# Relation layers of a graph network: a pair's four gathers follow two signals of TensorE, where sixteen followed one

## The chip, the cores and the metric

One core of a Trainium2 chip runs the whole program. Times are device microseconds (us) from the start to the end of one execution; the time of a kernel is the median of its runs. The engines are named as in the profile: PE is TensorE (its weight loads are PEld), DVE is VectorE, ACT is ScalarE, POOL is GpSimd, SP is SyncE, which here only starts transfers.

## The reference, cut to what matters

A graph has 3125 nodes, 103,125 directed edges sorted by their target node, and 16 relations. First comes a four-layer graph convolution, which the change does not touch. Then three relation layers follow, and these are the place of the change:

```python
seg = tgt * R + edge_type                    # R = 16 relations
msg = x[src]                                 # one row of 128 numbers per edge
agg = segment_sum(msg, seg, N * R).reshape(N, R, d)
cnt = segment_sum(ones, seg, N * R).reshape(N, R, 1)
agg = agg / clip(cnt, 1.0, None)             # mean per node and relation
out = einsum('nrd,rdo->no', agg, W_r) + x @ root_r + bias_r
x = relu(out)                                # not after the last layer
```

So each layer fetches one row of x per edge, adds the rows up per node and relation, divides by the counts, and multiplies each relation's mean by that relation's 128x128 matrix.

## The kernel before, in words

All of it is in `relations`. The edges lie in 808 tiles of 128. Four tiles (GT = 4) make a **group**, two groups make a **pair**; there are 101 pairs per layer. A group's edges end in a window of 20 neighbouring nodes, so its sums are a matrix of 128 features by 320 columns (16 relations x 20 nodes).

A row of x is kept as two 16-bit halves, high and low, 512 bytes together (`pair_0` to `pair_2` in memory, and `t.pairs` on the core). The two groups of a pair get their rows in two ways:

- The **gathered** group takes them with four indirect transfers of POOL (L1840), one per tile: 128 rows of 512 bytes each, into `t.msg[:, j]`, where j is the pair's number within a turn. Each transfer raises `s_got[j]` by 16. There are 8 such slots.
- The **filled** group takes them from the copy on the core: PE multiplies 28 short selection matrices with `t.pairs` (`fill`, L1890 to L1906; the matrices come by a transfer `pull` that SP starts), and ACT copies the result from PSUM to `t.smsg` (`take`, L2022 to L2031). The last matmul of a fill raises `s_ga`. SP waits for it before it starts the next `pull` into the same slot (L1788), ACT before it copies.

For each pair PE then runs in this order: `fill` of the **next** pair, `sums_gathered` (8 matmuls, L1916), `sums_filled` (14 matmuls, L1927), and after every fourth pair `apply` (32 matmuls with the relation matrices, L1936). `sums_gathered` waits for all four transfers of its pair. The last matmul of either sum raises `s_mm`; the semaphore starts at MM0 = 4, so after the gathered sum of pair j it stands at MM0 + 2j + 1, counted within the layer. DVE makes the one-hot matrices (L2080, L2084), scales the sums by the inverse counts (`mean`, L2090) and adds what `apply` gives to the nodes (L2117).

Eight pairs are a **turn**, the body of a hardware loop that runs 12 times per layer; five pairs are left at the end. Four pairs are a half-turn. The list of rows to fetch for a half-turn is written by ACT (`pick`, L1987 to L1991) when the same half of the turn before has been summed, and raises `s_pk`. In the kernel before this is the only thing that POOL waits for: then it issues the 16 gathers of four pairs one after another (L1837 to L1844). `held` (L202) is a wait followed by one increment of a semaphore that nobody reads.

Of the kernel before, what the change touches and what calls it, by code (L numbers as in the profile page):

```python
# [28 lines left out]
PAIRS = EDGE_TILES // GT // 2  # L29
# [172 lines left out]
def held(eng, sem, value, passed):  # L202

    eng.wait_ge(sem, value)
    eng.sem_inc(passed)
# [1476 lines left out]
NG = EDGE_TILES // GT  # L1682
KEYS = REL * WIN
BATCH = 8
HALF = BATCH // 2
TURN = 2 * BATCH
TP = TURN // 2
TURNS = NG // TURN
REST = NG - TURNS * TURN
RP = REST // 2  # L1690
# [5 lines left out]
MM0, EV0, AD0 = 4, 2, TURN  # L1696
PICKS = 6 * (TURNS + 1)
# [30 lines left out]
def relations(p, t):  # L1728
# [10 lines left out]
    s_pk, s_oh, s_mm, s_ev, s_ot, s_ad = (p.sem(n) for n in ("picked", "onehots", "sums", "means", "outputs", "added"))  # L1739
    s_ga, s_gv = p.sem("slots_filled"), p.sem("slots_taken")  # L1740
    s_tr, s_ht, s_hi, s_lo, s_so = (p.sem(n) for n in ("turned", "columns", "high", "rows_ready", "stored"))
    s_rt, s_rv, s_ab, s_bd, s_sc = (p.sem(n) for n in ("root", "root_added", "absolute", "bounds", "scales"))
    passed = p.sem("passed")
# [85 lines left out]
    @block.gpsimd  # L1829
    def _(e):  # L1830
        e.iota(t.iota, [[1, KEYS]], base=0, channel_multiplier=0,
               allow_small_or_imprecise_dtypes=True).then_inc(s_io, 1)
        e.wait_ge(s_io, 1)
        e.memset(t.smsg[64:128, :, SLOT_TILES - 1], 0.0).then_inc(s_io, 1)

        def gathers(l, ready, pairs):
            held(e, s_pk, ready, passed)  # L1837
            for j in pairs:
                for k in range(GT):
                    e.indirect_dma_start(  # L1840
                        out=t.msg[:, j, k].rearrange("p h f -> p (h f)"), out_offset=None,
                        in_=d[f"pair_{l}"].rearrange("n h f -> n (h f)"),
                        in_offset=bass.IndirectOffsetOnAxis(ap=t.pick[:, j * GT + k:j * GT + k + 1], axis=0)
                    ).then_inc(s_got[j], 16)  # L1844

        for l in range(3):
            if l:
                e.wait_ge(s_so, l * 7 * 16)
            with e.Fori(0, TURNS) as i:
                gathers(l, i * 6 + (l * PICKS + 1), range(0, HALF))  # L1850
                gathers(l, i * 6 + (l * PICKS + 4), range(HALF, TP))
            gathers(l, l * PICKS + 6 * TURNS + 1, range(0, HALF))
            gathers(l, l * PICKS + 6 * TURNS + 4, range(HALF, RP))

    @block.tensor
    def _(e):
# [416 lines left out]
```

## Time and profile before

| | us |
|---|---|
| median of 3 runs | 4810.56 |
| lowest, highest | 4801.87, 4812.13 |
| profiled execution, its own time | 4811.02 |
| span of the profiled execution, first to last instruction | 4809.3 |
| PE busy in that span | 3183.9 (66%) |
| POOL busy | 1209.1 (25%), 1157.1 of it in the 1212 gathers |
| mean granted clock of PE | 0.795 |

The profiled execution is like the timed ones: it lies 0.46 us over their median. The three relation layers fill the span from about 1664 us on. In the rows further down, a timeline line is: start, duration, engine, line, operation, how many of them were merged, and in brackets how long the engine stood idle before it and what ended that idle time. "issue" means that nothing which the profile shows was waited for. A granted clock of 1.00 is 2.4 GHz, 0.50 is 1.2 GHz.

### The profile page before, as it was taken

What the parts mean: (1) busy time and instruction counts of PE and PEld (TensorE: products, weight loads), DVE (VectorE), ACT (ScalarE), POOL (GpSimd) and SP (SyncE); (2) the same over time, 40 slices, a digit from 0 to 9 for tenths busy, and PEclk for the clock granted to TensorE, in tenths of its full rate; (3) what the DMA queues carried; (4) which work ended last, traced back from release to release, by engine and by line L of the source; (5) the groups of instructions that cost most, each with busy time, mean ns of one, the idle gap of its engine ahead of it and who ended that gap; (6) DMA issues with size and microseconds to landing.
All of it is one profiled execution on the core that took longest, in us unless ns stands there. A gap on an engine that the chain in (4) does not pass through costs nothing.

```text
span 4809.3 us, 79407 instructions
## 1 busy us (share of the span) xinstructions
PE 3183.9 (66%) x25480; PEld 1951.1 (41%) x25481; DVE 2229.0 (46%) x7967; ACT 1309.7 (27%) x3058; POOL 1209.1 (25%) x1251
## 2 busy tenths in 40 slices
PE   2217666677989656666767666666666567676767
PEld 1203333344555434443434444434344434343444
DVE  6758888855533233343434333333343334343434
ACT  0227777732221111111212211112121212121211
POOL 1020000000000133333343333333433343434342
PEclk8558889888999877777877777777777777787777
DMA  0010000011101422222222322222222322222222
GB/s 18 4 45 36 34 34 36 36 44 44 42 20 52 130 71 82 82 81 80 83 80 82 87 83 82 81 80 82 81 81 69 101 80 82 80 82 81 79 82 59
DMA packets 164627, 320.92 MB, mean 67 GB/s; under 512 B 33105, under 2 KB 127676, under 8 KB 154924
## 3 DMA queue, kind: packets, MB, share of 16 engines
q1 hardware_dynamic: 123532, 231.88, 15.5%
q0 software_dynamic: 40992, 87.70, 6.8%
q8 instruction: 60, 0.98, 0.1%
q14 instruction: 43, 0.35, 0.0%
HBM read 274.51 MB, written 44.96 MB: 66 GB/s over the span
## 4 chain that ended last, share of the span: by engine, by line
PE 31%; another core or an unknown queue 17%; issue 12%; ACT 4%; DVE 2%; ACTq 0%; DMA 0%; SPq 0%; DVEq 0%
PE psum L1927 10%; PE psum L1916 7%; PE psum L1936 6%; PE psum L1897 5%; ACT arena L2028 3%; PE psum L1905 2%; DVE arena L2090 1%; ACT arena L2030 1%; PE psum L1874 0%; DVE arena L2084 0%; PE psum L1975 0%; DVE arena L2117 0%; DVE arena L2080 0%; DMA arena<-in_gbase 0%
## 5 line engine op out<-in xcount | busy, mean ns | idle before, releaser
L1840 POOL DMA_INDIRECT arena<-pair,arena x1212 | 1157.1, 955 | 1963.2 <-ACT arena L1991 1525.7
L2028 ACT ACTIVATE arena<-psum 128x512 f16<-128x512 f32 x909 | 477.3, 598 | 2413.3 <-PE psum L1905 766.3
L1927 PE MATMUL psum<-arena 128*128 128x320 f16 x4242 | 801.8, 329 | 456.3 <-issue 456.1
L2090 DVE SCALAR_TENSOR_TENSOR arena<-psum,arena,work 128x320 f32<-128x320 f32 x606 | 325.8, 547 | 1397.5 <-remote 780.3
L1927 PEld LDWEIGHTS psum<-arena 128*128 128x128 f16 x4242 | 440.5, 104 | 771.5 <-issue 588.5
L1916 PE MATMUL psum<-arena 128*128 128x320 f16 x2424 | 483.8, 341 | 136.8 <-issue 122.3
L1897 PE MATMUL psum<-arena 128*32 128x256 f16 x7272 | 343.9, 307 | 289.7 <-ACT arena L2030 161.6
L1090 PE MATMUL psum<-arena,h 128*128 128x512 f16 x1750 | 486.7, 384 | 23.8 <-ACT work L1144 15.5
L2084 DVE TENSOR_SCALAR arena<-arena 128x320 f16<-128x320 f16 x2121 | 483.1, 298 | 0.0
L1936 PE MATMUL psum<-arena 128*128 128x160 f32 (+1 forms) x2496 | 359.1, 302 | 50.5 <-DVE arena L2090 50.5
L1091 PE MATMUL psum<-arena,h 128*128 128x128 f16 x1750 | 386.5, 221 | 0.0
L1916 PEld LDWEIGHTS psum<-arena 128*128 128x128 f16 x2424 | 232.5, 106 | 366.4 <-issue 255.5
L1936 PEld LDWEIGHTS psum<-arena 128*128 128x128 f32 x2496 | 340.6, 191 | 76.5 <-DVE arena L2090 76.5
L1897 PEld LDWEIGHTS psum<-arena 128*32 128x32 f16 x7272 | 191.4, 104 | 438.0 <-ACT arena L2030 202.1
L2117 DVE TENSOR_TENSOR arena<-arena,psum 128x20 f32 x606 | 106.4, 176 | 458.0 <-PE psum L1936 375.1
L2080 DVE TENSOR_SCALAR arena<-arena 128x320 f16<-128x320 f16 x1212 | 289.6, 301 | 44.8 <-ACT arena L1987 19.0
L950 POOL DMA_DIRECT2D h<-h x13 | 11.3, 876 | 1133.9 <-issue 673.7
L1090 PEld LDWEIGHTS psum<-arena,h 128*128 128x128 f16 x1750 | 172.9, 99 | 235.2 <-issue 26.3
L878 PE MATMUL psum<-h,work 128*128 128x512 f16 (+1 forms) x404 | 136.9, 428 | 196.4 <-DVE work L760 196.4
L1905 PE MATMUL psum<-arena 128*32 x909 | 186.6, 310 | 80.7 <-issue 80.5
L820 ACT ACTIVATE work<-h 128x128 f16<-128x128 f16 x707 | 216.5, 395 | 0.1
L869 PE MATMUL psum<-h,work 128*128 128x500 f16 x408 | 105.7, 406 | 116.8 <-ACT work L824 116.8
(260 smaller groups left out, 3211.8 us busy)
## 6 DMA issues: line engine op xcount, KB each, us to landing
work<-winv SPq DMA_DIRECT2D x75, 1280.0 KB, 5.8
arena<-pull SPq DMA_DIRECT2D x303, 224.0 KB
pull<-rows SPq DMA_DIRECT2D x101, 224.0 KB
arena<-pair,arena POOLq DMA_INDIRECT x1212
h<-work SPq DMA_DIRECT2D x12, 640.0 KB, 3.3
h<-h POOLq DMA_DIRECT2D x12, 640.0 KB, 7.4
pair<-arena SPq DMA_DIRECT2D x12, 256.0 KB
x_pad<-arena SPq DMA_DIRECT2D x1, 1600.0 KB, 7.3
```

The costliest lines, as they stand in the source:

```text
L1090: e.matmul(bank[:, at:at + 512], wt, adj[:, b, i * GN:i * GN + 512], start=a, stop=z)
L1091: m = e.matmul(bank[:, at + 512:at + GN], wt, adj[:, b, i * GN + 512:i * GN + GN], start=a, stop=z)
L1840: e.indirect_dma_start(out=t.msg[:, j, k].rearrange("p h f -> p (h f)"), out_offset=None, in_=d[f"pair_{l}"].rearrange("n h f -> n (h f)") ...
L1897: e.matmul(p.psum[CAP * (b % 4):CAP * (b % 4) + CAP, GATHER + c // 2, c % 2 * 2 * RF:(c % 2 + 1) * 2 * RF], t.pull[:, slot, b * CAP:(b + 1 ...
L1905: m = e.matmul(p.psum[0:CAP, GATHER + 3, 0:2 * RF], t.pull[:, slot, g0:g0 + CAP], flat[:, bass.ds(base, 2 * RF)], start=(s == 0), stop=(s ...
L1916: m = e.matmul(p.psum[:, 0, 0:KEYS], t.msg[:, j, tile, half, :], t.oh[:, j % 2, tile, :], start=(tile == 0 and half == 0), stop=(tile == G ...
L1927: m = e.matmul(p.psum[:, 1, 0:KEYS], t.smsg[:, j % 2, tile, half, :], t.soh[:, j % 2, tile, :], start=(tile == 0 and half == 0), stop=(til ...
L1936: m = e.matmul(p.psum[:, OUT, h * 256:h * 256 + n], t.wr[:, r, :], t.agg[h][:, r, :, :].rearrange("p g w -> p (g w)")[:, 0:n], start=(r == ...
L2028: e.activation(t.smsg[:, q, 2 * b:2 * b + 2].rearrange("p k h f -> p (k h f)"), p.psum[:, GATHER + b, :], ACT.Copy).then_inc(s_gv, 1)
L2080: e.tensor_scalar(t.oh[:, j % 2, k, :], t.iota[:, 0:KEYS], t.keys[:, j * GT + k:j * GT + k + 1], None, ALU.is_equal).then_inc(s_oh, 1)
L2084: e.tensor_scalar(t.soh[:, j % 2, c, :], t.iota[:, 0:KEYS], t.skeys[:, at:at + 1], None, ALU.is_equal).then_inc(s_oh, 1)
L2090: e.scalar_tensor_tensor(t.agg[h][:, :, k % BATCH, :], p.psum[:, k % 2, 0:KEYS].rearrange("p (r w) -> p r w", r=REL), t.back[:, l:l + 1], ...
```

## The change

POOL's gathers keep their number, their sizes and their order. Between them stand new waits. Before the first gather of a pair POOL waits until the fill of that same pair is done (`s_ga`); PE runs this fill directly before the gathered sums of the pair in front. Before the third gather it waits until the gathered sums of the pair in front are done (`s_mm`). The wait for the list of the half-turn stays where it was. The four calls pass the turn's number along.

```diff
-        def gathers(l, ready, pairs):
+        def gathers(l, turn, ready, pairs):
             held(e, s_pk, ready, passed)
             for j in pairs:
+                filled = turn * TP + (l * PAIRS + j + 1)
+                summed = turn * TURN + (MM0 + l * NG + 2 * j)
                 for k in range(GT):
+                    if k == 0:
+                        held(e, s_ga, filled, passed)
+                    elif k == 2:
+                        held(e, s_mm, summed - 1, passed)
                     e.indirect_dma_start(
                         out=t.msg[:, j, k].rearrange("p h f -> p (h f)"), out_offset=None,
...
             with e.Fori(0, TURNS) as i:
-                gathers(l, i * 6 + (l * PICKS + 1), range(0, HALF))
-                gathers(l, i * 6 + (l * PICKS + 4), range(HALF, TP))
+                gathers(l, i, i * 6 + (l * PICKS + 1), range(0, HALF))
+                gathers(l, i, i * 6 + (l * PICKS + 4), range(HALF, TP))
```

POOL's instructions at the head of the loop of the first relation layer, as they stood before. The name in brackets is that of a semaphore's first use in the program; here `node_ops_99` is `s_pk`, the list of rows.

```order
118 L1849 UNCONDITIONAL_BRANCH
119 L1849 ISA
120 L1840 DMA arena<-pair,arena 128x256 [waits node_ops_99]
121 L1840 DMA arena<-pair,arena 128x256 x15
122 L204 REGISTER_ALU
123 L1840 DMA arena<-pair,arena 128x256 [waits node_ops_99]
```

The same place now. Here `next_inputs_105` is `s_ga`, the fills, and `asked_101` is `s_mm`, the sums.

```order
118 L1855 UNCONDITIONAL_BRANCH
119 L1855 ISA
120 L204 ISA [waits node_ops_99]
121 L1846 DMA arena<-pair,arena 128x256 [waits next_inputs_105]
122 L1846 DMA arena<-pair,arena 128x256
123 L204 ISA
124 L1846 DMA arena<-pair,arena 128x256 [waits asked_101]
125 L1846 DMA arena<-pair,arena 128x256
126 L204 REGISTER_ALU
127 L1846 DMA arena<-pair,arena 128x256 [waits next_inputs_105]
128 L1846 DMA arena<-pair,arena 128x256
129 L204 REGISTER_ALU
```

No gather has moved past another; each two of them now stand behind a wait of their own, with a register sum that makes the awaited value. On PE, DVE, ACT and SP every instruction stands where it stood, with the same waits. PE's rows of the loop, from the kernel before, show where the two signals come from: the last L1905 raises `s_ga`, the last L1916 and the last L1927 raise `s_mm`.

```order
3897 L1893 ISA
3898 L1894 ISA
3899 L1897 MATMUL psum<-arena 32x256 x24
3900 L1899 MATMUL psum<-arena 32x256
3901 L1903 ISA
3902 L1905 MATMUL psum<-arena 32x256
3903 L1903 ISA
3904 L1905 MATMUL psum<-arena 32x256
3905 L1903 ISA
3906 L1905 MATMUL psum<-arena 32x256
3910 L1916 MATMUL psum<-arena 128x320 x8
3914 L1927 MATMUL psum<-arena 128x320 x14
```

This is one pair on PE, the rows between the last three being register sums; in the changed kernel the line numbers are 6 higher and nothing else differs.

## Rows read from the trace of the kernel before

**Rows 1.** The page: the span, and the chain that ended last by engine.

```profile
span 4809.3 us, 79407 instructions
PE 31%; another core or an unknown queue 17%; issue 12%; ACT 4%; DVE 2%; ACTq 0%; DMA 0%; SPq 0%; DVEq 0%
```

**Rows 2.** Instructions by group, 1739.1 to 2628.0: busy, mean ns | idle before, releasers.

```profile
L1927 PEld LDWEIGHTS psum<-arena 128*128 128x128 f16 x1232 | 126.4, 104 | 275.4 <-issue 226.7
```

**Rows 3.** Timeline of POOL: first gather of turn 1 and of the rest, layer 0.

```profile
1739.07 1.11 POOL L1840 DMA_INDIRECT arena<-pair,arena  x1 [35.13 <-ACT arena L1991]
2628.00 1.17 POOL L1840 DMA_INDIRECT arena<-pair,arena  x1 [29.56 <-ACT arena L1991]
```

**Rows 4.** Timeline, 3083 to 3105, no gather under way: fills, sums, take.

```profile
3083.01 1.47 PE L1897 MATMUL psum<-arena 128*32 128x256 f16 x24 [2.46 <-ACT arena L2030]
3089.10 0.84 PE L1897 MATMUL psum<-arena 128*32 128x256 f16 x24
3091.29 2.06 PE L1927 MATMUL psum<-arena 128*128 128x320 f16 x14
3093.28 0.84 PE L1897 MATMUL psum<-arena 128*32 128x256 f16 x24
3094.37 1.26 PE L1916 MATMUL psum<-arena 128*128 128x320 f16 x8
3102.72 0.84 PE L1897 MATMUL psum<-arena 128*32 128x256 f16 x24
3103.49 0.38 PE L1905 MATMUL psum<-arena 128*32 x2
3104.14 1.57 ACT L2028 ACTIVATE arena<-psum 128x512 f16<-128x512 f32 x3 [7.61 <-PE psum L1905]
```

**Rows 5.** Timeline, two bursts of sixteen gathers, 3023 to 3082.

```profile
3023.88 0.21 ACT L1987 ACTIVATE arena<-arena 128x16 int32 x1
3024.87 0.94 POOL L1840 DMA_INDIRECT arena<-pair,arena  x1 [28.89 <-ACT arena L1991]
3025.70 0.38 PE L1905 MATMUL psum<-arena 128*32 x2
3029.42 1.57 ACT L2028 ACTIVATE arena<-psum 128x512 f16<-128x512 f32 x3 [5.10 <-DMA h<-h]
...
3058.23 0.94 POOL L1840 DMA_INDIRECT arena<-pair,arena  x1 [13.58 <-ACT arena L1991]
3062.98 0.38 PE L1905 MATMUL psum<-arena 128*32 x2
3068.13 0.30 PE L1927 MATMUL psum<-arena 128*128 128x320 f16 x1 [1.12 <-issue]
3077.04 0.94 POOL L1840 DMA_INDIRECT arena<-pair,arena  x1 [0.30 <-issue]
3081.13 1.57 ACT L2028 ACTIVATE arena<-psum 128x512 f16<-128x512 f32 x3 [23.43 <-PE psum L1927]
```

**Rows 6.** Timeline, the burst of four gathers at the end of layer 0.

```profile
2659.75 4.61 PE L1936 MATMUL psum<-arena 128*128 128x160 f32 x32 [0.64 <-DVE arena L2090]
2660.24 0.94 POOL L1840 DMA_INDIRECT arena<-pair,arena  x1 [11.99 <-ACT arena L1991]
2663.98 0.94 POOL L1840 DMA_INDIRECT arena<-pair,arena  x1 [0.30 <-issue]
2665.07 0.38 PE L1905 MATMUL psum<-arena 128*32 x2
2666.26 1.57 ACT L2028 ACTIVATE arena<-psum 128x512 f16<-128x512 f32 x3 [6.63 <-PE psum L1905]
```

**Rows 7.** Stretches: time, busy of PE, PEld, DVE, ACT, POOL, PEclk, DMA, GB/s.

```profile
3026.40:3027.20 0.80, 0.80 (x6) 0.59 (x7) 0.80 (x3) 0.00 (x0) 0.66 (x1) 1.00 0.29 82
3003.00:3024.87 21.87, 21.23 (x205) 15.58 (x204) 10.62 (x43) 7.62 (x19) 0.00 (x0) 0.95 0.32 102
3024.87:3048.52 23.65, 10.96 (x87) 5.05 (x86) 6.65 (x26) 2.27 (x5) 15.20 (x16) 0.66 0.20 54
```

More of the change, by code:

```diff
@@ L1849, in _ @@
             with e.Fori(0, TURNS) as i:
-                gathers(l, i * 6 + (l * PICKS + 1), range(0, HALF))
-                gathers(l, i * 6 + (l * PICKS + 4), range(HALF, TP))
-            gathers(l, l * PICKS + 6 * TURNS + 1, range(0, HALF))
-            gathers(l, l * PICKS + 6 * TURNS + 4, range(HALF, RP))
+                gathers(l, i, i * 6 + (l * PICKS + 1), range(0, HALF))
+                gathers(l, i, i * 6 + (l * PICKS + 4), range(HALF, TP))
+            gathers(l, TURNS, l * PICKS + 6 * TURNS + 1, range(0, HALF))
+            gathers(l, TURNS, l * PICKS + 6 * TURNS + 4, range(HALF, RP))
     @block.tensor
```

## The prediction

> **What bounds the kernel now.** I read the page first: 4809.3 us of span, and a closing chain of which PE's own work is only 31%, "issue" 12% and an unknown queue 17% [rows 1]. So PE is on the path, but much of the path is time in which PE neither works nor waits for a named engine. The groups of eleven turns of the first relation layer say where: before the filled sums PE's loads stand idle 275.4 us, 226.7 of it "issue" [rows 2]. From the first gather of turn 1 to that of the rest of the layer pass 888.93 us, so 80.8 us a turn, 40.4 us a half-turn [rows 3].
>
> What would a half-turn cost without gathers? A stretch with none under way shows a pair every 4.18 us (3089.10 to 3093.28) and, with the relation matrices in it, one of 9.44 us (3093.28 to 3102.72) [rows 4]. Three and one are 22.0 us. A half-turn thus loses 18.4 us of 40.4, and the timeline shows it: the filled sums take 2.06 us for 14 matmuls in the free stretch [rows 4], but ten us into a burst they go one by one with 1.1 us between them [rows 5].
>
> The signals of PE are late there too. A fill that ends at 3103.87 lets ACT start at 3104.14, 0.27 us later [rows 4]. One that ends at 3026.08, when two gathers have begun, is heard at 3029.42, 3.3 us later; one that ended at 3063.36 only at 3081.13, and that is 3.15 us after the last of the sixteen gathers was over (3077.98) [rows 5]. So this is no wait for data: during a long run of gathers PE is slow to issue and slow to be heard, and both end soon after the run. I don't know the mechanism and don't need it. What matters is how it grows: after four gathers in a row (2660.24 to 2664.92) the next fill is heard 0.81 us after its end, 1.34 us after the last gather [rows 6].
>
> **The change part by part.** Nothing is removed: the same gathers, the same bytes. What goes is the run of sixteen; what comes is two waits per pair, and with them the lead. Before, a pair's rows had landed up to four pairs ahead; now the last two gathers are issued one pair ahead at most, and PE needs them next.
>
> First the new chain, as if PE were never disturbed. Gathers follow each other every 1.25 us (2660.24 to 2663.98 is three) [rows 6]. From the release to the first gather pass 0.78 us (the list ready at 3024.09, gather at 3024.87) [rows 5]. A gather's 64 KB move between 3026.40 and 3027.20 (82 GB/s for 0.80 us is just one gather), so it has landed 2.33 us after its start [rows 7]. A gathered sum takes 1.26 us [rows 4].
>
> - A plain pair, counted from one gathered sum's end to the next: 0.78 + 1.25 + 2.33 + 1.26 = 5.62 us. The next pair's first two gathers fit in: the fill ends 2.98 us after the sum (3091.45 to 3094.43) [rows 4], they start at 3.76, and the third is due at 6.40, as 3.76 + 2 x 1.25 = 6.26 allows.
> - The pair with the matrices: from the sum's end (3095.63) to the end of the next fill (3103.87) are 8.24 us [rows 4], long enough for its gathers; with the sum after it 9.4.
> - The pair behind that: its first gather waits for that fill, 8.24 + 0.78, its third comes 2.5 later, and its sum ends at 16.4, so 6.9 us.
>
> Two plain ones, 6.9 and 9.4 make 27.6 us per half-turn: 12.8 saved at best, since 18.4 of stall go and 5.6 of exposed gather time come.
>
> Then what is left of the disturbance. POOL is still at work 20 of these 27.6 us. Its waits break the run, and each break lets PE catch up; but the break needs PE's signal, and that signal is late. From below the cost is nothing: two gathers may be too short a run, as the 32 matmuls of `apply` took their 4.61 us beside three to four [rows 6]. From above, each of the two signals per pair is heard only after the sixteen-burst's tail: 0.78 + 2.19 for two gathers + 3.15 = 6.1 us, twice per pair, so 49 us per half-turn. Between the two I take the row that is nearest in kind, the run of four: per pair one run of four gathers, 4.69 us, its tail of 1.34 and the release of 0.78, together 6.8 us in place of 5.62. That is 1.2 us more for each pair, 32.4 per half-turn.
>
> Then PE's clock. PE works 22.0 of 32.4 us, 68%. A stretch with 97% shows a granted clock of 0.95, one with 46% shows 0.66 [rows 7]; in between I read 0.78, so some 43% of the time at 1.2 GHz. A pair at that level takes 6.09 us (3083.01 to 3089.10) in place of 4.18 [rows 4]. Four pairs, 43% of them, 1.9 us each, and about half of it on the chain: 1.5 us. That makes 34 us per half-turn, 6.4 less than now.
>
> The Trainium skill, Perfetto Trace Analysis, section Matmul Optimizations, speaks against the change here: the matmul engine scales with its use, so matmuls should come back to back in batches. By that rule every pair gets a gap and the clock stays low, which is the rival with the low clock below. The rows above show both levels within one turn, so the trace agrees that use matters, and leaves open how much use keeps the level.
>
> The small parts: a wait, an increment and a register sum twice per pair stand on POOL's sequencer. Behind a running gather (0.94 us) they are hidden; where POOL stands idle they are in the 0.78. Only later gathers are queued behind the waiting instruction; SP's transfers and the lists are not. SP's and ACT's waits for the fills stay, and are heard sooner if the tails shrink.
>
> The sum: 22 half-turns lie between the rows of 1739.07 and 2628.00, 66 in three layers. The first turns and the ends of the layers are 9.75 more; there the start of a layer loses its lead of 32 gathers, and I count half the gain. 6.4 x (66 + 4.9) = 454. From the profiled execution's 4811.0, which stands 0.5 over the median, that gives 4357 us.
>
> **The rivals.**
>
> - *The bursts' harm goes wholly.* For it: `apply` took 4.61 us beside the burst of four, without a gap [rows 6]. Against: the fill heard 3.3 us late after only two had begun [rows 5]. 27.6 us per half-turn, 4811 - 12.8 x 70.9 = 3904 us.
> - *Slower: PE's signals become the pace.* Before, POOL needed nothing of PE for sixteen gathers; now it asks twice per pair, through the very signals that gathers delay. For it: the 3.15 us of tail [rows 5]. Against: the 1.34 after four [rows 6]. With a tail of 3.15 a half-turn is 49 us, 4811 + 8.5 x 70.9 = 5414 us. It decides from a tail of 2.1 us on: 8 x (0.78 + 2.19 + 2.1) is the present 40.4.
> - *The clock stays low.* A pair then takes 6.09 us of PE's time, and its gathered sum, stretched by the same ratio of 6.09 to 4.18, 0.6 more; with tail a plain pair takes 7.4, the one behind the matrices 8.7, and if the matrices took twice their 4.6 us that pair 17. Together 40.5 us: no change, 4811 to 4820.
> - *The stalls are PE's own, not the gathers'.* Then pacing leaves the 18.4 us and adds the 5.6 of exposed gathers: 46 us per half-turn, 4811 + 5.6 x 70.9 = 5208 us. Against it: the end of a burst ends the stall [rows 5], and a burst of four has almost none [rows 6]. The Trainium skill, Runtime: NRT & Kernel Launch, section Instruction fetch mechanics, names one way to such a stall: a taken branch makes an engine wait for its code. Two stalls per pass of the loop, each beside a burst, don't bear that out.
> - *The waits do nothing.* They would be empty if PE were always ahead; but the fill awaited is the one that PE runs directly before the sum in front, so POOL cannot run four pairs ahead any more. No chance of its own.
>
> **How the numbers follow.** The forecast has 0.69, the full gain 0.12, PE's signals as the pace 0.11, the low clock 0.05 (about as often same as slower), the stalls of PE's own 0.03. So faster by over 0.2%, which is about what a measurement of this kernel can tell from no change, 0.81; within it 0.03; slower 0.16. The range goes down to 29 us per half-turn, 4811 - 11.4 x 70.9 = 4003, say 4000, and up to the low clock's 4820; that leaves out the slower cases, 0.14 to 0.16, and the last of the full gain.
>
> **What would show it.** Right: gathers in runs of two to four with POOL idle behind fills and gathered sums of PE, a half-turn of 31 to 37 us, the "issue" idle time of PE's loads down to a third or less, ACT released within about 1.5 us of a fill. The chain step is wrong if the gap between a gathered sum and the third gather is far from 0.78, or the sum does not follow the fourth gather by about 2.3. The tail step is wrong if fills are heard over 2 us after the last gather, or at once. The clock step is wrong if the granted clock in the layers leaves 0.70 to 0.90. The prediction falls as a whole if PE goes on issuing matmuls one by one although no more than four gathers stand in a row.

## The result, and the profile after

The changed kernel takes 4118.82 us, median of 8 runs (4109.27 to 4136.12), beside 4811.19 (4796.52 to 4815.19) for the kernel before: a ratio of 0.8566, with a 95% interval of 0.855 to 0.8582. Forecast were 4357 us, so the direction and the range held, but 692 us were gained where 454 were expected. Its profiled execution took 4104.49 us, 14 under that median and 706.5 less than the profiled execution of before; what follows is read from these two.

The page of the changed kernel: span, granted clock of PE in 40 slices (9 is 90% or more), the closing chain by engine, and two groups (busy, mean ns | idle before, releaser). Lines of the code stand 6 further down than before: the fill is L1903 to L1911, the gathered sums L1922, the filled sums L1933, the relation matrices L1942, ACT's taking of the fill L2034, the gathers L1846.

```profile
span 4102.8 us, 80589 instructions
PEclk8557888988899999899999998999999999999999
PE 24%; issue 10%; DVE 10%; DMA 8%; POOL 5%; another core or an unknown queue 1%; DVEq 1%; ACT 0%; SPq 0%; POOLq 0%; ACTq 0%
L1846 POOL DMA_INDIRECT arena<-pair,arena x1212 | 1160.4, 957 | 1274.0 <-PE psum L1911 665.2
L1922 PE MATMUL psum<-arena 128*128 128x320 f16 x2424 | 434.7, 329 | 552.5 <-DMA arena<-pair,arena 305.7
```

POOL issues the same 1212 gathers, but now waits between them for the fill of PE. In the chain [rows 1] the unknown queue went from 17% to 1%; in the burst of [rows 5] it had stood for 4.85 us in front of the fill that ACT heard late, at 3029.42. New in it are DMA with 8% and POOL with 5%: the gathers themselves now stand on the path, because the lead is gone. DVE went from 2% to 10%, of which more below.

The timeline of POOL, the first gather of turn 1 and that of the rest of the layer, in layer 0 of the changed kernel (start, us, engine, line, operation, count, idle before and releaser). It answers to [rows 3].

```profile
1742.37 0.94 POOL L1846 DMA_INDIRECT arena<-pair,arena  x1 [1.96 <-DMA h<-h]
2418.22 0.94 POOL L1846 DMA_INDIRECT arena<-pair,arena  x1 [1.90 <-PE psum L1911]
```

Eleven turns take 675.85 us instead of 888.93, so 30.7 us per half-turn instead of 40.4. Over the three layers, counted in the same way in both traces, it is 30.87 instead of 40.69.

Between these two gathers, the group of PE's loads ahead of the filled sums, which had 226.7 us of "issue" idle time [rows 2], and that of the gathered sums:

```profile
L1933 PEld LDWEIGHTS psum<-arena 128*128 128x128 f16 x1232 | 127.2, 103 | 57.5
L1922 PEld LDWEIGHTS psum<-arena 128*128 128x128 f16 x703 | 66.5, 105 | 208.1 <-issue 172.4 <-DVE arena L2096 8.7
L1922 PE MATMUL psum<-arena 128*128 128x320 f16 x705 | 127.0, 329 | 159.4 <-DMA arena<-pair,arena 76.5 <-DVE arena L2090 72.9 <-DVE arena L2086 10.0
```

The filled sums have no "issue" time left: PE runs them without gaps. What idle time there is now stands ahead of the gathered sum, the one place of a pair that waits for rows. The group puts just over half of it down to DVE, which the trace does not bear out: by the DMA packets, each gathered sum of the inner half-turns, other than the first of each four pairs, starts 0.50 to 0.61 us after the rows of its fourth gather have landed. So it is a wait for rows, and DVE's 10% of the chain may be too high in the same way. The 172.4 us of "issue" stand before the loads of the same sums, which start together with them (2521.54 and 2521.55 in one case).

A stretch from the timeline of the changed kernel: of POOL the first and the last gather of one run and the first of the next two, ACT's taking of the fill, and of PE the fill, sums and matrices that the reading needs:

```profile
2514.96 1.12 POOL L1846 DMA_INDIRECT arena<-pair,arena  x1 [1.96 <-PE psum L1911]
2515.91 2.06 PE L1933 MATMUL psum<-arena 128*128 128x320 f16 x14
2518.68 0.38 PE L1911 MATMUL psum<-arena 128*32 x2
2518.89 0.94 POOL L1846 DMA_INDIRECT arena<-pair,arena  x1 [0.30 <-issue]
2521.02 1.57 ACT L2034 ACTIVATE arena<-psum 128x512 f16<-128x512 f32 x3 [4.75 <-DMA h<-h]
2521.54 0.94 POOL L1846 DMA_INDIRECT arena<-pair,arena  x1 [1.71 <-DMA h<-h]
2521.55 1.26 PE L1922 MATMUL psum<-arena 128*128 128x320 f16 x8 [2.49 <-DMA arena<-pair,arena]
2522.64 3.74 PE L1933 MATMUL psum<-arena 128*128 128x320 f16 x14
2527.03 4.61 PE L1942 MATMUL psum<-arena 128*128 128x160 f32 x32 [0.64 <-issue]
2532.35 0.38 PE L1911 MATMUL psum<-arena 128*32 x2
2533.00 1.57 ACT L2034 ACTIVATE arena<-psum 128x512 f16<-128x512 f32 x3 [10.15 <-PE psum L1911]
2533.52 0.94 POOL L1846 DMA_INDIRECT arena<-pair,arena  x1 [7.29 <-PE psum L1911]
```

A run of four gathers goes from 2514.96 to 2519.83. Beside it PE works at its free pace: 2.06 us for the 14 matmuls of a filled sum, as in [rows 4]. But its fill, over at 2519.06, is heard by ACT only at 2521.02, 1.96 us later, which is 1.19 us after the last gather ended; POOL hears it at 2521.54 and begins the next run. So a pair takes 2521.54 - 2514.96 = 6.58 us, and within it run, tail and release follow each other. The fill that ended at 2532.73, when no gather had run for six us, is heard at 2533.00, after 0.27 us. Counted over the trace, 186 of 303 fills are heard more than 1 us late, and these 1.34 us (median; nine in ten 1.05 to 1.45) after the end of the last gather, whatever the time that PE had been done. The releaser "DMA h<-h" in two of these lines is what the inference picked; ACT and POOL wait there for PE's fill, as in the lines that name it.

### The profile page after: what moved, and what is told of

Its sections match the earlier page's. It is cut to its first block, busy times and chain, and to the rows that moved or that the text cites. A ratio compares the mean times of both kernels' runs of the same rounds, so it can differ in the third digit from the quotient of the medians.

```text
span 4102.8 us, 80589 instructions
## 1 busy us (share of the span) xinstructions
PE 2894.4 (71%) x25480; PEld 1917.6 (47%) x25481; DVE 2245.0 (55%) x7967; ACT 1309.6 (32%) x3058; POOL 1212.5 (30%) x1251
## 3 DMA queue, kind: packets, MB, share of 16 engines
q0 software_dynamic: 40992, 87.70, 8.1%
## 4 chain that ended last, share of the span: by engine, by line
PE 24%; issue 10%; DVE 10%; DMA 8%; POOL 5%; another core or an unknown queue 1%; DVEq 1%; ACT 0%; SPq 0%; POOLq 0%; ACTq 0%
DMA arena<-pair,arena 8%; PE psum L1922 8%; PE psum L1933 7%; PE psum L1942 6%; POOL arena L1846 5%; DVE arena L2090 4%; DVE arena L2086 3%; DVE arena L2123 1%; DVE arena L2096 1%; PE psum L1903 1%; PE psum L1911 1%; PE psum L1880 1%; DVEq L2123 0%; PE psum L1887 0%
## 5 line engine op out<-in xcount | busy, mean ns | idle before, releaser
L1846 POOL DMA_INDIRECT arena<-pair,arena x1212 | 1160.4, 957 | 1274.0 <-PE psum L1911 665.2
L2034 ACT ACTIVATE arena<-psum 128x512 f16<-128x512 f32 x909 | 477.3, 598 | 1663.6 <-PE psum L1911 1068.1
L1922 PE MATMUL psum<-arena 128*128 128x320 f16 x2424 | 434.7, 329 | 552.5 <-DMA arena<-pair,arena 305.7
L1933 PE MATMUL psum<-arena 128*128 128x320 f16 x4242 | 682.3, 316 | 0.0
L1922 PEld LDWEIGHTS psum<-arena 128*128 128x128 f16 x2424 | 228.8, 105 | 726.2 <-issue 580.2
L1933 PEld LDWEIGHTS psum<-arena 128*128 128x128 f16 x4242 | 440.9, 104 | 201.8
L1942 PE MATMUL psum<-arena 128*128 128x160 f32 (+1 forms) x2496 | 357.7, 302 | 50.6 <-issue 38.1
L1942 PEld LDWEIGHTS psum<-arena 128*128 128x128 f32 x2496 | 339.2, 190 | 77.3 <-issue 58.2
L1903 PE MATMUL psum<-arena 128*32 128x256 f16 x7272 | 256.1, 276 | 13.6 <-issue 11.3
L1903 PEld LDWEIGHTS psum<-arena 128*32 128x32 f16 x7272 | 167.4, 96 | 90.6 <-issue 85.0
L1199 DVE SCALAR_TENSOR_TENSOR work<-psum,lnbuf,rows 128x256 f32<-128x256 f32 (+1 forms) x100 | 37.7, 444 | 266.1 <-PE psum L1102 266.1
```

The lines of the kernel that those rows point to most:

```text
L1846: e.indirect_dma_start(out=t.msg[:, j, k].rearrange("p h f -> p (h f)"), out_offset=None, in_=d[f"pair_{l}"].rearrange("n h f -> n (h f)") ...
L1903: e.matmul(p.psum[CAP * (b % 4):CAP * (b % 4) + CAP, GATHER + c // 2, c % 2 * 2 * RF:(c % 2 + 1) * 2 * RF], t.pull[:, slot, b * CAP:(b + 1 ...
L1922: m = e.matmul(p.psum[:, 0, 0:KEYS], t.msg[:, j, tile, half, :], t.oh[:, j % 2, tile, :], start=(tile == 0 and half == 0), stop=(tile == G ...
L1933: m = e.matmul(p.psum[:, 1, 0:KEYS], t.smsg[:, j % 2, tile, half, :], t.soh[:, j % 2, tile, :], start=(tile == 0 and half == 0), stop=(til ...
L1942: m = e.matmul(p.psum[:, OUT, h * 256:h * 256 + n], t.wr[:, r, :], t.agg[h][:, r, :, :].rearrange("p g w -> p (g w)")[:, 0:n], start=(r == ...
L2034: e.activation(t.smsg[:, q, 2 * b:2 * b + 2].rearrange("p k h f -> p (k h f)"), p.psum[:, GATHER + b, :], ACT.Copy).then_inc(s_gv, 1)
```

## The experiments

They are told in the order of what they ask. Three change the gathers themselves, the others only who waits for what. Half-turns are the mean over 33 turns of a trace, counted as in [rows 3]; the kernel before has 40.69 us there and the changed one 30.87.

### Are the gathers the cause of the loss, and what of them?

**e5_no_gathers**: the kernel before without the gathers and the wait for them.

```diff
...
-                for k in range(GT):
-                    e.indirect_dma_start(
...
-                e.wait_ge(s_got[j], turn * (16 * GT) + got(l, j, 0))
```

> The kernel before without its 1212 gathers and without the waits of the gathered sums for them; the slots are set to zero once, so the gathered part of every sum is missing. Theory A: all of the 18.4 us that a half-turn loses comes from the gathers; 22.0 us per half-turn are left, 4811 - 18.4 x 75.75 = 3417 us (3380 to 3500). Theory E (PE's stalls are its own, code fetch at the loop's branch): they stay, 4500 us or more.

Measured: 3467.70 us, ratio 0.722 (0.7205 to 0.7234). The same PE work, loops and branches are left, and 1335 us go (the kernel before took 4802.39 beside this run). Spread over all 75.75 half-turns (66 inner ones and 9.75 of first turns and ends) that is 17.6 us, against the 18.4 that the prediction read as lost from one of them. It is within the range expected. PE's code and loops are as before but for the one wait, so stalls of its own, by its code, are ruled out as the cause.

**e7_burst_half_bytes**: the kernel before, sixteen gathers in a row, each with rows of half the size.

```diff
...
-                        out=t.msg[:, j, k].rearrange("p h f -> p (h f)"), out_offset=None,
-                        in_=d[f"pair_{l}"].rearrange("n h f -> n (h f)"),
+                        out=t.msg[:, j, k, 0], out_offset=None,
+                        in_=d[f"pair_{l}"].rearrange("n h f -> (n h) f"),
```

> The kernel before, sixteen gathers in one go, but each row fetched is 256 bytes, half of it (the low halves of the gathered rows stay zero and the rows are others). Theory G (the moved bytes disturb PE): the loss of 18.4 us per half-turn falls by about half, 4100 to 4250 us. Theory H (what POOL does to issue a gather, or the number of rows, disturbs PE): no change, 4811 us within 1%.

Measured: 4808.73 us, ratio 1.0018 (1.0004 to 1.0031). From the page's table of queues (packets, MB, share of 16 engines), first this kernel, then the kernel before:

```profile
q0 software_dynamic: 40992, 47.99, 5.0%
```

```profile
q0 software_dynamic: 40992, 87.70, 6.8%
```

45% of the queue's bytes are gone and nothing of the time is. The disturbance is not one of bandwidth.

**e8_burst_plain**: the kernel before, where each gather is a plain transfer of POOL, from 128 rows that lie one after the other, of the same size.

```diff
-                    e.indirect_dma_start(
-                        out=t.msg[:, j, k].rearrange("p h f -> p (h f)"), out_offset=None,
-                        in_=d[f"pair_{l}"].rearrange("n h f -> n (h f)"),
-                        in_offset=bass.IndirectOffsetOnAxis(ap=t.pick[:, j * GT + k:j * GT + k + 1], axis=0)
-                    ).then_inc(s_got[j], 16)
+                    at = (j * GT + k) % 24 * P
+                    e.dma_start(t.msg[:, j, k].rearrange("p h f -> p (h f)"),
+                                d[f"pair_{l}"][at:at + P].rearrange("n h f -> n (h f)")).then_inc(s_got[j], 16)
```

> The kernel before, but each gather is a plain transfer of the same size issued by POOL: 128 neighbouring rows of 512 bytes into the same slot (the gathered rows are others). Theory H1 (any transfer that POOL issues disturbs PE, as its descriptors are made in the same way): with a pitch of about 1 to 1.25 us the loss stays at 13 to 18 us per half-turn, 4400 to 4811 us. Theory H2 (only the fetch by a list of rows does): PE runs at its own 22 us per half-turn, 3420 to 3600 us.

Measured: 3478.17 us, ratio 0.7241 (0.7227 to 0.7256), 10 us above the kernel without any gathers. Span and chain by engine on its page, its group of transfers, and a burst of sixteen in the timeline with the fills beside it (the fill's last matmuls are L1903 here, ACT's taking is L2026):

```profile
span 3477.9 us, 79407 instructions
PE 37%; DVE 10%; issue 3%; DVEq 1%; ACT 0%; DMA 0%; SPq 0%; ACTq 0%
L1841 POOL DMA_DIRECT2D arena<-pair x1212 | 647.4, 543 | 1136.9 <-ACT arena L1989 1026.8
2216.39 8.71 POOL L1841 DMA_DIRECT2D arena<-pair  x16 [21.59 <-ACT arena L1989]
2222.05 0.38 PE L1903 MATMUL psum<-arena 128*32 x2
2222.64 1.57 ACT L2026 ACTIVATE arena<-psum 128x512 f16<-128x512 f32 x3 [2.76 <-PE psum L1903]
2226.24 0.38 PE L1903 MATMUL psum<-arena 128*32 x2
2226.82 1.57 ACT L2026 ACTIVATE arena<-psum 128x512 f16<-128x512 f32 x3 [2.36 <-PE psum L1903]
```

Sixteen stand in a row as before, with the same 40992 packets and 87.70 MB. In the middle of this burst a fill that ends at 2222.43 is heard at 2222.64, after 0.21 us, and the next, which falls behind the burst, after 0.20. No fill of the 303 is heard more than 1 us late. So neither the number of POOL's transfers, nor their bytes, nor their signals disturb PE: it is the fetch by a list of rows. It also keeps POOL longer, 957 ns each and 1.25 us apart [rows 6] against 543 ns. That the plain burst is shorter, 8.71 us, is not the reason: the runs of eight gathers of e6 below take 9.9 us and do harm. Whether PE is hurt by the longer work on POOL or by something else of this fetch was not separated.

### Which of the two waits does it, and how long may a run be?

**e1_fill_only**: the change without its second wait.

```diff
-                    elif k == 2:
-                        held(e, s_mm, summed - 1, passed)
```

> The changed kernel without the wait before the third gather; the wait for the fill before the first one stays. Theory A (run and tail): a pair costs one run of four gathers, 4.7 us, and then the time until the fill is heard, 1.3 us after the last gather, and 0.5 to 0.8 until the next gather. Most runs are four long already (233 of the changed kernel's 372), so nothing changes on plain pairs: 4119 us within 1%. Theory B (the landing of the last two gathers sets the pace, the wait for the sums is a link of that chain): the 97 runs of two become runs of four, each saves 1.5 to 2 us: about 4040 us. Theory C (it needs breaks after two gathers): slower than 4200 us.

Measured: 4111.48 us, ratio 0.8555 (0.8538 to 0.8572): the whole effect. Runs are now four gathers 283 times out of some 300, and a half-turn is 30.84 us. In the changed kernel the second wait parts the gathers of only 49 of the 303 pairs into two and two, and no time is seen in it. In the other pairs the awaited sum had run by then.

**e2_sum_only**: the change without its first wait.

```diff
-                    if k == 0:
-                        held(e, s_ga, filled, passed)
-                    elif k == 2:
+                    if k == 2:
```

> The changed kernel without the wait for the fill; the wait for the gathered sums of the pair in front before the third gather stays. Theory A: again one run of four per pair (two of a pair, two of the next), its signal heard after the run: 6.6 to 6.8 us per plain pair, 4119 us within 1.5%. Theory B: the first two gathers of a pair go out earlier, but the last two still follow the sum, so the chain of 5.6 us and what is late on it stays: 4119 us too, or up to 100 us less in the pairs with the relation matrices. Theory C (the fill's signal is the one that spares PE): back towards 4400 us or more.

Measured: 4054.4 us, ratio 0.8431 (0.8409 to 0.8454), 64 us faster than the change. A run again has four gathers (295 times), now the last two of one pair and the first two of the next. So either wait alone makes the same rhythm; in this one a run reaches half a pair further ahead. That this is where the 64 us come from is likely by e3 below, but was not tried by itself.

**e6_runs_of_eight**: only the wait for the fill, at every second pair.

```diff
-                    if k == 0:
+                    if k == 0 and j % 2 == 0:
                         held(e, s_ga, filled, passed)
-                    elif k == 2:
-                        held(e, s_mm, summed - 1, passed)
```

> One wait per two pairs: before the first gather of every even pair of a turn, for its fill; eight gathers then go in one run. Theory A (a long run harms more than its length): the tail lies between the 1.3 us after four and the 3.15 after sixteen, and PE is slowed towards the run's end: 32 to 35 us per half-turn, 4150 to 4450 us, slower than the changed kernel. Theory F (each break costs the same 1.3 + 0.6, so half as many breaks are better): (9.7 + 1.9) / 2 = 5.8 us per plain pair, 27 us per half-turn, about 3880 us.

Measured: 4311.11 us, ratio 0.8981 (0.8965 to 0.8997), a half-turn of 33.78 us. The timeline of one run of eight (fills are L1901 to L1909 here): its second and last gather, and PE and ACT at its end.

```profile
2019.90 0.94 POOL L1844 DMA_INDIRECT arena<-pair,arena  x1 [0.30 <-issue]
2022.50 4.61 PE L1940 MATMUL psum<-arena 128*128 128x160 f32 x32 [0.64 <-issue]
2027.41 0.94 POOL L1844 DMA_INDIRECT arena<-pair,arena  x1 [0.30 <-issue]
2027.96 0.28 PE L1901 MATMUL psum<-arena 128*32 128x256 f16 x1 [0.41 <-issue]
2029.36 0.30 PE L1901 MATMUL psum<-arena 128*32 128x256 f16 x3 [1.12 <-issue]
2030.09 0.64 PE L1901 MATMUL psum<-arena 128*32 128x256 f16 x8 [0.43 <-issue]
```

In the first eight us of the run the relation matrices still take their 4.61; then the matmuls of the fill come one, three and eight at a time, with up to 1.1 us between them, until 2030.09, 1.74 us after the last gather's end at 2028.35. That is the picture of [rows 5], cut off early. Fills that are late are heard 1.79 us after the last gather (median of 82). So the tail grows with the run: 1.34 us after four, 1.79 after eight, and 3.15 after sixteen, in [rows 5] and in the median of the 67 runs of that length.

### Is the break enough, and what does the lost lead cost?

**e4_own_landing**: no wait for PE; after each pair POOL waits for its own rows to land.

```diff
-                    if k == 0:
-                        held(e, s_ga, filled, passed)
-                    elif k == 2:
-                        held(e, s_mm, summed - 1, passed)
...
                     ).then_inc(s_got[j], 16)
+                held(e, s_got[j], turn * (16 * GT) + got(l, j, 0), passed)
```

> No wait on PE at all: after each pair's four gathers POOL waits until these have landed, then goes on; the list of a half-turn is the only other wait, so the lead of up to four pairs is back. Theory A (a break after four gathers is what counts, whoever makes it): run of 4.7, landing 1.4 after the last gather's end, release 0.8: 6.9 us per pair, 27.6 per half-turn, less than now as nothing is exposed: about 3900 us (3850 to 4000). Theory D (PE is spared only because POOL stands still until PE is heard): the breaks are too short by then, PE falls behind through a half-turn: 4300 us or more.

Measured: 4064.69 us, ratio 0.8446 (0.8424 to 0.8468); runs of four (281), a half-turn of 30.80 us. All of the gain, and 54 us more, comes without asking PE for anything: what counts is that the run is broken, not by whom. The time is 165 us above the number that this theory gave and outside its range, and well below that of its rival. Two successive runs in its timeline:

```profile
2025.57 0.94 POOL L1842 DMA_INDIRECT arena<-pair,arena  x1 [2.27 <-DMA arena<-pair,arena]
2032.68 0.94 POOL L1842 DMA_INDIRECT arena<-pair,arena  x1 [2.33 <-DMA arena<-pair,arena]
```

Here a run, its landing and the next release take 7.11 us, so this pause is longer than the one for PE's fill (6.58 above). Over the 66 inner half-turns it is 7.70 us in the mean (a run of 4.85 and a pause of 2.86), where the theory counted 6.9, and four of these are the half-turn. So it was the run with its landing that was counted too short.

**e3_lead_one**: only one wait per pair, and with a lead: the first gather waits for the gathered sum of the pair two in front.

```diff
                     if k == 0:
-                        held(e, s_ga, filled, passed)
-                    elif k == 2:
-                        held(e, s_mm, summed - 1, passed)
+                        held(e, s_mm, summed - 3, passed)
```

> One wait per pair, before the first gather, for the gathered sums of the pair two in front: POOL may be one pair further ahead than in the changed kernel. Theory A: still one break per pair, but no landing is waited for and POOL goes on during the relation matrices: 4 x 6.6 = 26.5 us per half-turn in place of 30.7, about 3830 us (3780 to 3930). Theory B: with the landing off the path PE runs at its own 22 to 24 us per half-turn, 3500 to 3650 us. Theory C: with the lead the signals are heard before they are needed, the runs grow to eight and more, PE stalls again: 4119 us or more.

Measured: 3917.81 us, ratio 0.8148 (0.813 to 0.8166), a half-turn of 28.54 us; 201 us faster than the change. The time lies in the range of theory A, but a half-turn is 2 us over the 26.5 that it counted. Of some 300 runs 275 have four gathers and 12 have seven or eight. Its timeline: the first gather of three runs and the last of the first one, ACT's taking (L2032), the fill (L1901 to L1909) and the gathered sum (L1920):

```profile
2005.74 0.94 POOL L1844 DMA_INDIRECT arena<-pair,arena  x1 [1.90 <-PE psum L1931]
2007.76 0.38 PE L1909 MATMUL psum<-arena 128*32 x2
2008.07 1.26 PE L1920 MATMUL psum<-arena 128*128 128x320 f16 x8
2009.77 0.94 POOL L1844 DMA_INDIRECT arena<-pair,arena  x1 [0.30 <-issue]
2011.75 1.57 ACT L2032 ACTIVATE arena<-psum 128x512 f16<-128x512 f32 x3 [4.82 <-PE psum L1931]
2012.39 0.94 POOL L1844 DMA_INDIRECT arena<-pair,arena  x1 [1.67 <-PE psum L1931]
2013.63 0.84 PE L1901 MATMUL psum<-arena 128*32 128x256 f16 x24 [2.40 <-ACT arena L2034]
2014.72 1.26 PE L1920 MATMUL psum<-arena 128*128 128x320 f16 x8
2019.02 0.95 POOL L1844 DMA_INDIRECT arena<-pair,arena  x1 [1.84 <-PE psum L1931]
```

The gathered sum no longer waits for rows: 2014.72 has no idle time in front. Yet runs start 6.65 and 6.63 us apart. Now it is ACT that hears the fill late: over at 2008.14, it is taken at 2011.75, 1.04 us after the last gather, and the next fill waits 2.40 us for ACT. The tail is still there, and sets the pair by ACT's wait as well as by POOL's. Since the rows lie ready, a pair behind the matrices passes in 5.23 us (mean of 66), where the changed kernel has 7.00.

**e9_lead_two**, as e3 with a lead of one pair more (for all but the first pair of a turn; the expectation speaks of each list's first pair, but `j` counts within the turn):

```diff
-                        held(e, s_mm, summed - 3, passed)
+                        held(e, s_mm, summed - (5 if j else 3), passed)
```

> The lead of one pair, lengthened by one: a pair's first gather waits for the gathered sum of the pair three in front (for the first pair of a half-layer's list still two in front). Theory A (a run of four, its tail and the release, 6.65 us a pair, set the pace wherever PE waits for nothing else, and the lead only removes the wait for landing): plain pairs cannot become faster than 6.65 us; only the pair with the relation matrices can be covered, so a half-turn lies between 4 x 6.65 = 26.6 and the 28.5 us that the lead of one shows, a time of 3785 to 3918 us. Rival R (the longer lead lets POOL run through two pairs without a break, and the harm of a run of eight returns): runs of eight in the trace and a half-turn towards 33.8 us, 4150 to 4311 us.

Measured: 4105.23 us, ratio 0.8527 (0.8512 to 0.8542). The floor of 3785 was not neared. The trace has 35 runs of eight and 9 of seven, eleven or twelve, beside 207 of four: the rival's mechanism, though its price came out below its range, since most runs stayed at four. In its timeline the second gather of a run of eight, DVE's scaling of the sums (L2094) and the relation matrices (L1940) behind that run:

```profile
2044.16 0.94 POOL L1844 DMA_INDIRECT arena<-pair,arena  x1 [0.31 <-PE psum L1931]
2054.30 1.01 DVE L2094 SCALAR_TENSOR_TENSOR arena<-psum,arena,work 128x320 f32<-128x320 f32 x2 [7.20 <-remote]
2055.37 6.39 PE L1940 MATMUL psum<-arena 128*128 128x160 f32 x32 [7.18 <-DVE arena L2094]
```

The run's last gather ends at 2052.69. DVE takes up two sums that PE had ended by 2048.19 only at 2054.30, 1.61 us after the run, and the matrices wait for it; then they take 6.39 us instead of 4.61, at a granted clock of 0.71 (2055 to 2062). So a lead must not let POOL run through two pairs. One pair is enough here.

**e10_runs_of_two** and **e11_two_and_two** add to e3 a second wait in the middle of the pair. In the first it is for the filled sum of the pair two in front (`summed - 2`), which PE runs directly behind the gathered sum awaited before; in the second it is for the pair's own fill (`filled`). The expectations speak of the pair in front in both places. First e10, then e11:

```diff
                     if k == 0:
                         held(e, s_mm, summed - 3, passed)
+                    elif k == 2:
+                        held(e, s_mm, summed - 2, passed)
```

```diff
                     if k == 0:
                         held(e, s_mm, summed - 3, passed)
+                    elif k == 2:
+                        held(e, s_ga, filled, passed)
```

> The lead of one pair, with a second wait in the middle of it: the first gather waits for the gathered sum of the pair two in front, the third for the filled sum of the pair in front, so runs of two gathers, each ended by a signal of PE. Theory A2 (a tail of about 1.3 us stands behind every run, however short): two rounds of 0.78 + 2.19 + 1.3 are 8.5 us a pair, 34 us a half-turn, 4300 us. Theory S (PE is slowed only some 4 us into a run, so after two gathers its signals come at once, within 0.3 us): two rounds of 0.78 + 2.19 + 0.27 are 6.5 us a pair at most, beside an undisturbed PE, 25 to 28.5 us a half-turn, 3670 to 3918 us.

> As the runs of two, whose second wait was empty (the filled sum had run before the first two gathers were issued, and the trace shows runs of four as without it): here the third gather waits for the fill of the pair in front, the next thing that PE runs, so that runs of two should appear. Theory A2 (a tail of 1.1 to 1.3 us stands behind a run of two as behind one of four): the break in the middle costs 0.78 and the tail, 4.69 + 1.2 + 0.78 + 1.2 + 0.78 = 8.6 us a pair, 34 us a half-turn, 4300 us. Theory S (after two gathers PE's signals come at once, within 0.3 us, and PE runs undisturbed): 6.5 us a pair at most, 25 to 28.5 us a half-turn, 3670 to 3918 us. If the fill always runs before the second gather is issued, the wait is empty once more: runs of four and 3902 us.

Measured: 3902.14 us (0.8104, 0.8088 to 0.8119) and 3889.32 us (0.8082, 0.8063 to 0.8101). Neither settled what it asked. In both the wait was passed before POOL came to it nearly every time, and runs stayed at four (273 and 276; e11 has 34 of two). What the tail of a run of two by itself costs is open. Where e11 has two and two, with 0.7 to 0.9 us between, the tail did not go: 11 fills are heard late there, 1.10 us after the last gather (median), where it is 1.32 after four in the same trace. Of the kernels that fetch all rows they are the fastest here: e11 is 5.6% faster than the change and 19.2% faster than the kernel before.

## Why the prediction was right in direction and too small in size

**The loss of 18.4 us per half-turn lay in the gathers**: right. Without them the kernel takes 3467.70, with as many transfers of the same size issued plainly 3478.17. A half-turn without them, counted from gathered sum to gathered sum, takes 22.6 us, where 22.0 was counted.

**The run is what hurts, and breaking it cures it**: right. One by one issue of PE is gone, and e4 shows the cure with a break of another kind. Four in a row, eight and sixteen give half-turns of 30.87, 33.78 and 40.69 us.

**The tail step** (4.69 of run, 1.34 of tail, 0.78 of release, 6.8 us for a plain pair): right in kind and nearly in size. The two plain pairs of a half-turn take 6.63 and 6.73 us (means of 66), and the tail is 1.34 us in the median, the very number that the one run of four showed [rows 6]. The run is a little longer (4.74 us in the median) and the release shorter (0.52 us from ACT's start to POOL's, 2521.02 to 2521.54).

**The chain step** (0.78 us from a gathered sum to the third gather, 2.33 from the fourth gather to its sum): only in part. Where POOL did wait there, the third gather came 0.80 us after the sum, but that was in 49 of 303 pairs. And a plain pair's sum starts some 2.75 us after its fourth gather: the rows land after 2.2 us, and 0.55 us follow that were not counted.

**The pair with the matrices**: 9.4 + 1.2 = 10.6 expected, 10.53 measured, but by luck. The 1.2 us were for a late signal, and the fill behind the matrices is heard after 0.27 us (median of 66, none over 1 us). What makes this pair longer is, for some 0.8 us, a wait of the next gathered sum for its rows, and for 0.2 filled sums that are slow. The trace shows the fourth gather of the next pair, SP's transfer of the inverse counts (1280 KB) and that sum:

```profile
2021.71 0.94 POOL L1846 DMA_INDIRECT arena<-pair,arena  x1 [0.30 <-issue]
2021.77 0.33 SPq L1770 DMA_DIRECT2D work<-winv  x1
2028.24 1.26 PE L1922 MATMUL psum<-arena 128*128 128x320 f16 x8 [0.88 <-DMA arena<-pair,arena]
```

The packets of this gather are over at 2027.52, 5.8 us after its start (5.9 in the median of the 66), where it is 2.2 in the other pairs. The prediction did not have this meeting of the two transfers. That SP's transfer is what holds the gather up is read from the trace; no run took it away.

**The pair behind the matrices**: this term was mis-sized. 6.9 + 1.2 = 8.1 was counted, 7.00 us is the mean and 6.63 the median. The 1.2 us of tail were added to every pair, but this pair's gathers wait for the fill behind the matrices, the one that is heard after 0.27 us because no gather has run just before. No tail stands in this pair, and the 6.9 of its chain needed nothing on top.

**The clock term** (+1.5 us): this one failed. A granted clock of 0.78 was read off between two stretches, by PE's busy share [rows 7]. The pair of 6.09 us that it took for one at the low level stood at a mean clock of 0.67, between the two levels, and its own working gives 1.6 us (4 x 0.43 x 1.9, halved), not 1.5. One window of 500 us in the layers (time, busy and count of PE, PEld, DVE, ACT, POOL, granted clock, DMA share, GB/s), of the kernel before and of the changed one:

```profile
1900.00:2400.00 500.00, 340.04 (x2907) 211.52 (x2904) 192.47 (x756) 96.47 (x240) 194.23 (x202) 0.77 0.28 81
```

```profile
1900.00:2400.00 500.00, 376.50 (x3788) 271.77 (x3786) 249.62 (x978) 125.17 (x311) 247.99 (x260) 0.95 0.37 108
```

At 75% of busy time the clock stood at 0.95, outside the 0.70 to 0.90 that the prediction gave as bounds for this step. Nor does the share settle the clock: over the same window e1 has 0.97 at 74% and e6 0.89 at 76%. The 0.66 of [rows 7] was taken in a stretch of matmuls issued singly, which the changed kernel has no more. Filled sums near the low level do occur (3.74 us at 2522.64, granted clock 0.53), and that one stood in front of the matrices and made its pair longer, 11.1 us; but only 16 of the 264 in the inner half-turns take over 3 us.

**The ends of the layers**: too small as well. They were counted at half the gain, 4.9 half-turns' worth for 9.75. The inner 66 half-turns gave 66 x (40.69 - 30.87) = 648 us, so of the 706.5 us 58 are left for the ends, 6.0 us for each of the 9.75, 61% of the inner gain. Why they gained more than half was not looked into by a run.

The sum of the misses, per half-turn: 0.3 us because layers 1 and 2 were slower before than the one that was read (40.69 instead of 40.4), 1.5 of clock, 1.1 of the pair behind the matrices, 0.3 of the other three pairs (24.2 counted, 23.9 measured), 0.2 of rounding up. That is 3.4, times 66 some 225 us; the ends are 27 more. Together they are the 252 us by which the change gained more than forecast between the profiled executions.

**The signs it named**: the runs of two to four came. The half-turn of 30.87 us lies just under the 31 to 37 that it gave, and ACT was to be released within about 1.5 us of a fill, which 165 of the 303 fills exceed.

**The rivals.** *The harm goes wholly* falls: the tail is there, and 3904 is not reached by this change. *PE's signals become the pace* is what happened in kind: POOL is released by them in nearly every pair. But it was to decide from a tail of 2.1 us on, and the tail is 1.34. *The clock stays low* falls by the windows above. The Trainium skill, Perfetto Trace Analysis, section Matmul Optimizations, has the matmul engine's power follow its use, for which matmuls should run back to back in batches. By that rule the gaps in every pair would have kept the clock down; here the trace disagrees with that consequence: the clock was 0.95 with an idle time of over 0.5 us ahead of 267 of the 303 gathered sums, and 0.77 in the kernel before, where PE issued its matmuls singly late in each burst. *Stalls of PE's own* falls by e5 and e8. The Trainium skill, Runtime: NRT & Kernel Launch, section Instruction fetch mechanics, has an engine stall after a taken branch whose target is not among the pages at hand; with every branch in place these two runs have 3% of "issue" in their chains. *The waits do nothing* falls for the first wait; of the second it is nearly true (e1).

**What stays open**: how a fetch by a list of rows delays PE's issue and its signals. Shown are the conditions (list of rows, run length, not bytes, not the count of transfers). That PE works freely for the first us of a run and slows later suggests something that fills up, but no run shows it.

## What to carry to other kernels

Fetches by a list of rows that POOL issued in long runs cost far more here than their own time, on an engine that was not waiting for their rows; look for matmuls that come singly with "issue" in front, and for signals that arrive just after the last fetch. Break the run into about four with a wait that keeps one step of lead, and price what is left as run + tail + release, but only in pairs whose awaited signal comes right behind a run: where the fetching engine has stood idle, the signal was heard at once, and no tail is to be added. Runs of two by themselves were not measured. Do not read a clock off between two busy shares: 74% went with 0.97 here and 76% with 0.89.

## What the runs showed of the hardware that was not expected

- 1212 gathers by a list of rows, in runs of sixteen, cost 1324 us over the same number of plain transfers of the same size and packets on the same queue (4802 against 3478), and halving their bytes changes nothing (ratio 1.0018).
- The lateness of PE's signals is tied to the end of the run and grows with its length: 1.34 us after four, 1.79 after eight, 3.15 after sixteen (67 runs), while a fill is heard 0.2 to 0.3 us after its own end when no such fetch is under way, or a burst of plain ones is.
- Over the same 500 us PE was granted 0.95 at 75% busy in the changed kernel, and 0.77 at 68% in the kernel before.
- A gather issued 0.06 us ahead of a transfer of 1280 KB from another queue landed 5.8 us after its start (median of 66 such gathers 5.9), where the fourth gathers of the other pairs land after 2.2.
